# Moving the products of probabilities with values behind the up projection, next to the second score group

## The diff under test

In steps 4 to 11 of TensorE's list, both halves of `heads` move behind the second half of `up` and behind `x_T`. The second score group of the next tile moves from behind `heads_back` to directly behind `heads`, ahead of `heads_back`. The lists of the other engines stay as they are, and so does every wait.

```diff
--- before.py
+++ after.py
@@ -494,8 +494,8 @@
             up(2, 1, (a_qk, 5))
             x_T(6, (a_v, 5))
             heads_back(3, (a_oT, 3))
+            score_group(4, 1)
             for s in range(4, 12):
-                score_group(s, 1)
                 scores_T(s, 0, (v_hm, s - 2))
                 heads_T(s - 1, (a_hT, s + 2))
                 scores_T(s, 1, (v_hm, s - 2), (a_lsum, s - 2))
@@ -510,12 +510,12 @@
                 scores_T(s, 3, (v_out, s - 2))
                 values(s + 2, (a_exp[2], s))
                 up(s - 1, 0, (a_h2T, s - 1))
+                up(s - 1, 1, (a_qk, s + 2))
+                x_T(s + 3, (a_v, s + 2))
                 heads(s, 0, (a_exp[3], s))
                 heads(s, 1)
-                up(s - 1, 1, (a_qk, s + 2))
-                x_T(s + 3, (a_v, s + 2))
+                score_group(s + 1, 1)
                 heads_back(s, (a_oT, s))
-            score_group(12, 1)
             scores_T(12, 0, (v_hm, 10))
             scores_T(12, 1, (v_hm, 10), (a_lsum, 10))
             heads_T(11, (a_hT, 14))
```

## The program it belongs to

```python
h = _layernorm(x) * (1 + ca) + sa
q, k, v = jnp.split(h @ Wqkv, 3, axis=-1)
q, k = rope(rmsnorm(q, q_norm_w)), rope(rmsnorm(k, k_norm_w))   # per head of 16
mask = (q_idx >= k_idx) & (q_idx - k_idx <= 127)
scores = jnp.where(mask, jnp.einsum('bqhd,bkhd->bhqk', q, k) * scale, -jnp.inf)
o = jnp.einsum('bhqk,bkhd->bqhd', softmax(scores), v)
x = x + ga * (o.reshape(b, s, h) @ Wo)
h = _layernorm(x) * (1 + cb) + sb
gate = argmax(softmax(h @ Wg.T)); prob_sel = prob[gate]
y = 4 * prob_sel * (Bw[gate] @ (A[gate] @ h))                    # per token
out = x + gb * y
```

## The kernel as it stood

| what | value |
|---|---|
| time, median of 3 runs | 274.8 us (274.27 to 277.34) |
| the profiled execution | 277.39 us, span 275.7 us |
| mean granted TensorE clock | 0.981 |
| TensorE busy | 256.1 us (93%) |
| TensorE weight loads busy | 193.4 us (70%) |
| VectorE busy | 220.4 us (80%) |
| ScalarE busy | 143.1 us (52%) |
| GpSimd busy | 162.6 us (59%) |

### One profiled run, no edit

The page is one execution under the profiler, slowest core; times in us unless marked ns, Lnnn a source line. Parts: engine busy times, 40 slices in busy tenths (PEclk is TensorE's granted clock), DMA queues, the critical chain, the costliest instruction groups (busy, mean ns, idle before and its releaser), DMA issues.

```text
span 275.7 us, 8382 instructions
## 1 busy us (share of the span) xinstructions
PE 256.1 (93%) x2966; PEld 193.4 (70%) x2966; DVE 220.4 (80%) x484; ACT 143.1 (52%) x393; POOL 162.6 (59%) x250
## 2 busy tenths in 40 slices
PE   8868889999999999999999999999999999897765
PEld 8635556777678787877777777777777777675543
DVE  2596999998888898989889898989888988875430
ACT  2325356655564656555665755656656564533320
POOL 2063999858566366777692758676874564707000
PEclk9977999999999999999999999999999999999997
DMA  6994000000000000000000000000000000000000
GB/s 201 356 333 163 0 4 1 2 2 21 1 21 4 19 2 23 1 21 2 4 23 0 21 0 21 5 23 0 21 2 23 0 23 2 0 21 21 1 20 19
DMA packets 7896, 9.85 MB, mean 36 GB/s; under 512 B 1568, under 2 KB 6704, under 8 KB 7728
## 3 DMA queue, kind: packets, MB, share of 16 engines
q1 hardware_dynamic: 6768, 8.41, 8.9%
q10 hardware_dynamic: 1088, 0.92, 1.2%
HBM read 7.22 MB, written 2.11 MB: 34 GB/s over the span
## 4 chain that ended last, share of the span: by engine, by line
PE 81%; DVE 8%; DMA 3%; issue 3%; ACT 3%; POOL 1%; ACTq 1%; DVEq 0%; POOLq 0%
PE ps L265 41%; PE ps L260 21%; PE ps L331 9%; PE ps L353 5%; PE ps L352 5%; DMA normw<-kw 3%; DVE ps L948 1%; DVE negm L954 1%; DVE shifted L960 1%; ACT hmT L715 1%; DVE sinw L1057 1%; ACT kT L666 0%; POOL rs L1384 0%; DVE rr L937 0%; DVE hm L1037 0%
## 5 line engine op out<-in xcount | busy, mean ns | idle before, releaser
L1429 POOL TENSOR_SCALAR_AFFINE_SELECT own_p<-expT 128x512 f32<-128x512 f32 x64 | 41.7, 661 | 18.9 <-ACT expT L681 18.8
L1423 POOL TENSOR_SCALAR_AFFINE_SELECT prev_p<-expT 128x512 f32<-128x512 f32 x48 | 31.9, 674 | 33.4 <-ACT expT L681 33.4
L265 PE MATMUL ps<-wqkv_s,hT 128*128 128x512 f32 (+1 forms) x128 | 49.5, 514 | 1.3 <-ACT hT L623 0.7
L681 ACT ACTIVATE expT<-ps 128x512 f32<-128x512 f32 x64 | 36.6, 596 | 24.6 <-PE ps L260 23.9
L960 DVE TENSOR_TENSOR shifted<-ps,negm 128x512 f32<-128x512 f32 x64 | 42.9, 684 | 0.8
L260 PE MATMUL ps<-ident,shifted 128*128 128x128 f32 x256 | 39.4, 278 | 3.5 <-DVE shifted L960 1.9
L954 DVE TENSOR_REDUCE negm<-ps 128x8 f32<-128x1024 f32 x32 | 39.2, 1224 | 2.8
L260 PEld LDWEIGHTS ps<-ident,shifted 128*128 128x128 f32 x256 | 29.1, 141 | 12.4 <-DVE shifted L960 5.6
L1384 POOL TENSOR_TENSOR rs<-ve,pow_s 128x1 f32<-128x1 f32 x32 | 17.6, 550 | 32.1 <-DVE ve L995 19.8
L265 PE MATMUL ps<-up_s,h2T 128*128 128x264 f32 (+1 forms) x128 | 35.5, 401 | 1.1 <-ACT h2T L623 1.1
L265 PE MATMUL ps<-down_g,hmT 128*128 128x256 f32 x128 | 32.1, 396 | 1.7 <-ACT hmT L715 1.7
(11 more groups left out here) (88 smaller groups left out, 435.5 us busy)
## 6 DMA issues: line engine op xcount, KB each, us to landing
out<-obuf SPq DMA_DIRECT2D x16, 128.0 KB, 1.7
xs<-x SPq DMA_DIRECT2D x3, 512.0 KB, 9.0
wmod_s<-wmod SPq DMA_DIRECT2D x1, 1024.0 KB, 11.2
gates<-gate_rows SPq DMA_DIRECT2D x1, 1024.0 KB, 5.1
wqkv_s<-wqkv SPq DMA_DIRECT2D x1, 768.0 KB, 8.2
wmod_s<-wmod ACTq DMA_DIRECT2D x1, 512.0 KB, 4.6
up_s<-up_t SPq DMA_DIRECT2D x1, 512.0 KB, 11.1
down_s<-down SPq DMA_DIRECT2D x1, 512.0 KB, 12.0
```

Source lines behind the costliest of these rows:

```text
L265: last = pe.matmul(dst, lhs_t(k), rhs(k), start=(k == 0), stop=(k == parts - 1))
L681: act.activation(expT[:, c, :, :].rearrange("p h q -> p (h q)"), ps[:, B_T[c], :], ACT.Exp).then_inc(a_exp[c], 1)
L1423: pool.affine_select(out=prev_p[:, c, :, :], in_=expT[:, c, :, :], compare_op=ALU.is_ge, fill=0.0, base=-1, pattern=[[0, CH], [-1, P]], ch ...
L1429: pool.affine_select(out=own_p[:, c, :, :], in_=expT[:, c, :, :], compare_op=ALU.is_ge, fill=0.0, base=0, pattern=[[0, CH], [1, P]], chann ...
```

## Measured

The edit cost 2.6% of the run time.

The changed kernel takes 281.89 us (median of 4 runs, 281.36 to 283.12) against 276.07 us before (274.27 to 277.52, 4 runs beside it): ratio 1.0257, 95% interval 1.0215 to 1.03. It is slower by 2.6% by this ratio; the two medians themselves are 5.8 us or 2.1% apart. In the later runs the kernel before had a median of 274.95 us over 13 runs, against which the difference is 6.9 us or 2.5%.

The account below looks back on a forecast made before the run. TensorE was taken to bound the repeated part; seven tiles at 1.05 us lost and the last at 0.65 gave 8.0 us, so 282.8, taken as 282.2 us since small gaps may close, range 279.0 to 284.3.

Parts of the forecast that it names:

- TensorE bounds it, and nothing behind absorbs the loss: Repeated part: the chain of waits is TensorE but for 0.9% over 18 us; TensorE is full again behind `on`.
- 1.05 us per tile, 8.0 us in all: Transpose of `on` 1.05 us later in seven tiles, gaps and gains counted, 0.65 in the last: 8.0 us.
- a gap of 0.41 us inside its products: Weight loads before the products' second half: this 0.41 us goes, as own_p will be ready long before.
- the eighth: The last changed tile, followed by two shifted transposes: a loss of 0.65 us instead of 1.05.
- 0.6 us off its 8.0: Whole kernel: 282.2 us taken instead of the summed 282.8, since small gaps may close.
- About 0.75 us of it is the wait for `on`: Behind heads_back: 0.43 us of shifted transposes can't cover the 1.49 until `on` ends; new wait about 0.75 us.
- Two switches between tiled and full-array work go: TensorE's list per tile: two switches fall away, taken as 0.15 us gained each, an estimate from the 0.41 us gap.
- The other way out: Dropped switches, ready own_p and sooner `on` win 0.2 us per tile, ending at 273.2 us; faster by over 1%: 0.04.

## Review

### Why the prediction was right, and where its sum was off

**The cause.** The change is slower because it takes work out of the gap between the last product of probabilities with values and the transpose that needs their normalised result, and TensorE, which bounds the kernel, waits there. The way is 2.5 us long in after's profile: copy out of PSUM by ScalarE (0.60 us), transpose, reciprocal and multiplication by VectorE, with every handover between engines. When the last transpose of this way read data that were ready (the result of the tile before), in the same order, the kernel took 278.99 us where the changed one took 281.89 and the one before 274.95; the repeated part got 4.02 us of the 7.50 back. The same edit in the kernel before changed nothing (130.67 against 130.61 us). The rest of the loss was not taken away by a run: by the rows it is the wait for the copy ahead of heads_back and for qk ahead of up's second half (0.23 us in a wide step) and the two steps that the edit didn't cover. The clock has no part in it: the granted clock over the repeated part was 1.00 in every kernel.

**"TensorE bounds it, and nothing behind absorbs the loss": right.** The repeated part, from the transpose of `on` of tile 3 to that of tile 12, grew from 130.61 to 138.11 us, and the steps with wide scores from 14.79 to 15.75 each. VectorE's reciprocal came later relative to its own list, with up to 2.0 us of idle time before it, and in seven steps that cost little by itself: with ready data for the transpose it idled as long (1.83 us), and TensorE no longer waited for `on`. In the last step it did cost something that the sum had put at nothing. After the late `on` of tile 11 VectorE was behind with its own list, and TensorE's next scores waited for it to free their bank:

```profile
215.12 0.59 PEld L331 LDWEIGHTS ps<-kT,qT 32*64 32x64 f32 x32 [0.41 <-issue]
215.15 0.91 PE L331 MATMUL ps<-kT,qT 32*64 32x192 f32 x32 [0.20 <-DVE shifted L960]
```

They started 6.24 us after the transpose of `on` instead of 5.94 (203.73 to 209.67 before). With the products alone moved it was 5.94 again (212.33 to 218.27).

**"1.05 us per tile, 8.0 us in all": right in kind, somewhat too large.** In the tile that the sum was laid out for (around 139 to 147 us), the transpose of `on` came 6.91 us after up's first half (139.99 to 146.90) against 6.15 before (139.09 to 145.24): 0.76 us and not 1.05. The sum put the first product 2.56 us behind up's first half, and it came at 2.45; it gave the products 2.05 us and they took 1.97; oT and its handovers took 0.91 and not 0.95, and heads_back to the transpose of `on` 1.58 and not 1.64. That makes the 0.29. In a wide tile it was 6.92 against 6.00, 0.92 us more. So the sum was too large for its own tile, and that tile was not typical: the move removed a gap of 0.41 us inside its products that six of the eight steps never had. The two errors work against each other. The seven steps that the sum put at 7.35 us gave 6.56, the eighth gave 0.60 where 0.65 was expected, and the last step, which the sum did not have, gave 0.34: together 7.50. The forecast took 0.6 us off its 8.0 by a guess, and 282.2 us beside 281.89 is in part luck. The measured medians differ by 5.8 us beside the first runs of before, and by 6.9 against the 13 later ones.

**"About 0.75 us of it is the wait for `on`": right in place, a little high.** The weight loads idled up to 0.8 us there and the matmuls 0.51; taking the wait away gave 0.6 us per step. In a wide step another 0.23 us is in front of up's second half, whose weights waited 0.47 us and went on 0.11 us after qk ended, and in front of heads_back, whose weights waited for oT in all eight steps. Both waits were in the sum.

**"Two switches between tiled and full-array work go": wrong by one.** Putting products and scores side by side removed one gap. The gap in the weight loads between them was 0.21 us in after, as large as the 0.21 between the products and up before: going from blocks of 128 rows and 17 columns to blocks of 32 and 64 is itself a switch. The Trainium skill's page "TensorEngine Tiling (Array Packing)", section Key Properties, states that changing the tiling mode, not just the tile, drains the array; this case's trace agrees with it, by the 0.21 us between two tiled groups of different shape. The trace shows the gap in the weight loads, not what fills it. The gap of 0.41 us inside the products did go, as forecast, but most steps had no such gap to lose.

**The other way out, a gain of 0.2 us per tile if the saved gaps and an earlier `on` outweigh the wait: it had no room.** Its savings were real but for one switch, and all of them are inside the net loss. VectorE did finish hm (the chosen expert's hidden values) earlier, and then idled, because its next operation waited for heads_back.

**Two parts that don't add.** With the products alone moved behind up the kernel took 282.79 us; with the score group alone moved ahead of the transposes of oT it took 280.44 us. Against 274.95 us that is 7.8 and 5.5, while both together cost 5.8 to 6.9. With the products alone moved, the wait stood ahead of the transposes of oT (0.91 us); with the score group alone moved, behind them (0.51 us). The score group placed ahead of the transposes of oT fills the first half of the way and so takes back a part of what moving the products costs: the repeated part is 138.11 us with both and 139.87 with the products alone.

### What to carry to other kernels

When an engine that bounds the kernel hands work to others and needs it back, write down the length of that way (here 2.5 us from the last product to the transpose of `on`) and the own work that stands in it, separately for each return: a block that moves from inside the way to ahead of it delays the return by its full time, less the slack that the return had. Neighbours of like kind are worth little against this: side by side, the two tiled groups saved one gap of about 0.2 us, and the waits cost 0.96 us per step net. Before changing such an order, compare stretches of the trace between two marks inside the repeated part, since start and end of a launch moved by 3.65 us here although their part of the lists had not changed.

### What the runs showed of the hardware

- Between two tiled groups of different block shapes the weight loads stood for 0.21 us, no less than between a tiled group and full-array work (0.17 to 0.21 us in the same step).
- The handovers were nearly the same in every kernel: where TensorE waited for `on`, its weight loads went on 0.06 us after `on` ended, in the changed kernel and in the one with the score group alone moved, and in the tile around 139 to 149 us rden started 0.70 to 0.77 us after heads_back in all six kernels.
- The granted clock at the end of a launch differed between profiled executions with the same last instructions: 0.74 over the last 5.7 us before and 1.00 over the last 4.6 us after, with 1.6 us between their lengths from the last first half of up. TensorE was busy 3.32 of the 5.4 us ahead of the low stretch and 2.83 of 4.9 us at the same place of the one that stayed at 1.00. Why the clock was lower in the one is not shown.
